# A loop over pairs of experts, written out as straight code

### What does this kernel compute?

```python
def expert(muW, gW, gqa, gqb, gs, uW, uqa, uqb, us, dW, dqa, dqb, ds, w):
    xe = x + w @ muW.T
    gate = jax.nn.silu(_fused_linear(xe, gW, gqa, gqb, gs, w))
    up = _fused_linear(xe, uW, uqa, uqb, us, w)
    return _fused_linear(gate * up, dW, dqa, dqb, ds, w)
...
outs = jax.vmap(expert, ...)(..., soft)
y = jnp.einsum('fth,tf->th', outs, scalar).reshape(b, s, h)
...
x = x + attn(xn) + ffn(xn)
```

### What does the change do?

The helper that all five engine programs use to go through the experts now emits each expert's steps in straight code, with the expert's number and every wait's value as constants. `expert`, `tile` and all steps are unchanged, and so is the alternation of the buffers: odd experts use buffer 1, even ones buffer 0.

```diff
@@ -745,11 +745,8 @@
         for t in range(B):
             tile(e, t, ws, first and t == 0, last)
 
-    expert(0, 0, first=True)
-    with eng.Fori(0, F // 2 - 1) as i:
-        expert(2 * i + 1, 1)
-        expert(2 * i + 2, 0)
-    expert(F - 1, 1, last=True)
+    for e in range(F):
+        expert(e, e % 2, first=e == 0, last=e == F - 1)
```

### What did one profiled run look like?

How to read it: one execution, slowest core, us unless ns; L and a number is a source line. 1 busy time by engine, 2 the same in 40 slices (tenths; PEclk the granted TensorE clock), 3 DMA queues, 4 the chain that set the end, 5 groups by cost and what they waited for, 6 DMA issues and landing times. The chain is left out here.

```text
span 1513.3 us, 25349 instructions
## 1 busy us (share of the span) xinstructions
PE 1332.3 (88%) x6528; PEld 890.0 (59%) x6528; DVE 1007.5 (67%) x2360; ACT 706.4 (47%) x1186; POOL 734.5 (49%) x774
## 2 busy tenths in 40 slices
PE   6886999588999999999999999989999999999855
PEld 4664777255566656566566655555666566665533
DVE  6876778556766776677667766666777667676433
ACT  3555445244444545455454554444445455544411
POOL 1334222246555556565455556555555565555524
PEclk9998999699999999999999999999999999999977
DMA  5776222223223333232332333223332232222235
GB/s 178 214 201 191 64 64 77 78 73 92 81 72 96 104 81 86 88 98 82 88 89 80 90 101 91 80 74 90 103 88 72 90 101 86 79 83 62 70 115 200
DMA packets 106987, 149.56 MB, mean 99 GB/s; under 512 B 17441, under 2 KB 55457, under 8 KB 105697
## 3 DMA queue, kind: packets, MB, share of 16 engines
q1 hardware_dynamic: 105696, 143.80, 32.2%
q0 software_dynamic: 1152, 4.19, 0.7%
HBM read 109.40 MB, written 38.14 MB: 97 GB/s over the span
## 5 line engine op out<-in xcount | busy, mean ns | idle before, releaser
L1304 POOL TENSOR_TENSOR h<-h,scalar_rep 128x512 f32<-128x512 f32 (+1 forms) x128 | 165.1, 1290 | 469.8 <-DVE h L1116 415.7
L1199 ACT ACTIVATE prob<-score_ps 128x512 f32<-128x512 f32 x256 | 152.7, 596 | 426.9 <-PE score_ps L1397 425.3
L1057 DVE CUSTOM_DVE_ANT_0 max_ps<-max_ps,causal_bf 128x128 f32<-128x128 f32 (+3 forms) x411 | 209.7, 510 | 125.0 <-PE max_ps L1382 119.1
L84 PE MATMUL expert_gu<-x_hi,expert_w 128*128 128x512 f32 x384 | 191.0, 498 | 7.1 <-issue 7.1
L1382 PE MATMUL max_ps<-k_stack,q_stack 96*128 96x128 bf16 (+3 forms) x411 | 132.1, 321 | 65.6 <-DVE row_max L1057 62.4
L1264 POOL TENSOR_TENSOR eh_lo<-h,eh_hi 128x512 fp32r<-128x512 f32 (+1 forms) x128 | 161.2, 1280 | 15.5 <-ACT eh_hi L1155 12.5
L85 PE MATMUL expert_gu<-x_lo,expert_w 128*128 128x512 f32 x384 | 154.9, 403 | 0.0
L1382 PEld LDWEIGHTS max_ps<-k_stack,q_stack 96*128 96x128 bf16 x411 | 40.3, 98 | 193.8 <-DVE row_max L1057 122.1
L86 PE MATMUL expert_gu<-x_hi,expert_w 128*128 128x512 f32 x384 | 154.2, 402 | 0.0
L1397 PE MATMUL score_ps<-q_stack,k_stack 99*128 99x512 bf16 (+3 forms) x512 | 123.6, 302 | 4.7 <-ACT prob L1202 2.8
L84 PE MATMUL expert_out<-eh_hi,expert_w 128*128 128x512 f32 x256 | 110.6, 432 | 2.9 <-DVE eh_lo L1022 1.5
(11 more groups left out here) (193 smaller groups left out, 3200.1 us busy)
## 6 DMA issues: line engine op xcount, KB each, us to landing
soft_rep<-sw_scr SPq DMA_DIRECT2D x128, 128.0 KB
scalar_rep<-sw_scr SPq DMA_DIRECT2D x64, 256.0 KB, 3.6
qk_scr<-qk_split SPq DMA_DIRECT2D x64, 192.0 KB, 2.7
v_scr<-v_tok SPq DMA_DIRECT2D x8, 1024.0 KB, 3.9
v_stack<-v_scr SPq DMA_DIRECT2D x32, 256.0 KB, 3.2
y_scr<-low SPq DMA_DIRECT2D x32, 256.0 KB, 2.1
q_stack<-qk_scr SPq DMA_DIRECT2D x64, 96.0 KB
k_stack<-qk_scr SPq DMA_DIRECT2D x64, 96.0 KB
```

What stands on the lines that cost most here:

```text
L84: nc.tensor.matmul(out, w_hi, x_hi, start=start, stop=False)
L1057: nc.vector.tensor_tensor_reduce(out=bank[:, 0:wd], in0=bank[:, 0:wd], in1=g["causal_bf"][:, TT - wd:TT], scale=1.0, scalar=NEG, op0=ALU.a ...
L1199: nc.scalar.activation(o, s_ps[:], ACT.Exp, scale=SCALE).then_inc(exped, 1)
L1304: nc.gpsimd.tensor_tensor(h[c][rows], h[c][rows], srep[rows], ALU.mult).then_inc(scaled, 1)
```

### What were the times without the change?

| | |
|---|---|
| time, median of 3 | 1518.46 us |
| the profiled execution's own time | 1515.03 us |
| its span | 1513.3 us |
| TensorE matmul busy | 1332.3 us (88%), 6528 instructions |
| VectorE busy | 1007.5 us (67%) |
| GpSimd busy | 734.5 us (49%) |
| ScalarE busy | 706.4 us (47%) |
| mean granted TensorE clock | 0.957 |
| instructions in the span | 25349 |
| queues that carry instructions | 54 packets, 0.88 MB and 85 packets, 0.69 MB |

### What was predicted before the run?

The prediction took TensorE to bound the experts' phase, 9 tenths busy or more in nearly every slice. Two jumps gave 9.5 us and register arithmetic nothing: 1518.5 - 9.5 = 1509.0 us, 8 times in 10 between 1504.5 and 1513.5.

### What happened to the run time?

Slower: a run takes 0.97% more time than it did.

The kernel after takes 1530.3 us (median of 6 runs, 1526.56 to 1543.11), the kernel before beside it 1517.49 us (6 runs, 1515.49 to 1519.22): a ratio of 1.0097, 95% interval 1.0056 to 1.0137. The change made the kernel slower by about 13 us. The profiled execution is the slowest of the six (1543.11 us), so its rows show more loss than the median. Further down, one of four executions of the kernel with GpSimd alone in straight code (1547.0 us) lies in the slow state, over 1.5% above the fastest of that kernel, and is left out of its times and its ratio.

What follows compares the result with a forecast made beforehand.

Steps and rivals of the forecast that it cites:

- Register arithmetic I put at nothing: In all engines' waits inside the loop: removing the register arithmetic behind them was taken to save nothing.
- they show no wait "<-issue": At experts 0 and 7, already straight code: no such wait appears, held against the fear of badly fetched straight code.
- the jumps are on the path: At the loop's two jumps back: TensorE idles 7.1 us in two waits, at most 3.6 us each; ScalarE about as much.
- the 9.5 us for the jumps: At the two seams with a jump: 4.73 us more at the first, the same taken for the second, 9.5 us together.
- the strongest way to the slower side: Straight code for six experts fetched worse, 4.7 us stall at each: 18.9 us more, 1537 us; slower by over 0.2%: 0.04.
- dips of the clock may fall differently: In the step after a seam's mix, which varies by some 3 us: part of the gain may be given back.

### Why was the prediction wrong?

The change was predicted to save 9.5 us, and made the kernel 12.8 us slower.

- **The main cause.** Without its register arithmetic GpSimd starts its subtractions on the low-rank parts about 0.16 us earlier (in most groups 0.20 us after VectorE's first small operation of the row-maximum split, instead of 0.36 us). That lets the subtractions hold two of VectorE's four operations of 0.17 us, for 1.30 and 1.12 us, where one was held for 1.26 us: in 27 of 32 groups, against 5 of 32 before. TensorE, which bounds the kernel, waits for the row maxima behind them, 81.1 us in all instead of 62.4, and the matmuls of probabilities by values that follow took 99.6 instead of 86.5 us, since more of them ran near the lower clock level. On a chip where the kernel before took 1510.16 us, it took 1524.17 us with GpSimd alone in straight code, 1494.74 us with every engine but GpSimd in straight code, and 1452.32 us with all in straight code and one wait more, which keeps GpSimd's subtractions behind the four small operations, so that none is held.
- **The step that failed: "Register arithmetic I put at nothing, since the steps inside the loop take no longer than those outside."** The term put at nothing was the largest of the sum. With the other engines' gain of 15.4 us (1494.74 against 1510.16 us), a net loss of 12.8 us puts its cost at 12.8 + 15.4 = 28 us, an estimate across two chips; with the other engines in the loop it measured 14 to 15 us. Why it is larger beside straight code, no run shows. A few tenths of a us on an engine that is busy half the time cost nothing by themselves, but they set when it meets another engine. And the trace of before already held the evidence: in expert 7, straight code, VectorE's second and fourth small operations took 1.30 and 1.12 us, and the interval behind its step 3, counted from 0, was 20.54 us, where it was 18.07 or 18.24 us for the experts inside the loop. The prediction read the intervals at the seams inside the loop, and said of experts 0 and 7 only that they show no wait "<-issue". A stall is not the only trace of a different timing.
- **Right: the jumps are on the path.** In the kernel before, two jumps back stalled TensorE for about 3.6 us each, and the step over one took 4.7 to 5.0 us longer. The stalls vanished as predicted. With the holds removed, straight code beats the loop by 17.5 us (1452.32 against 1469.77 us), of which 10.8 us are the jumps. So the 9.5 us for the jumps were about right, while the whole gain of straight code, 15.4 us on every engine but GpSimd and 17.5 us on all of them without holds, was well above them.
- **Also wrong: the strongest way to the slower side.** The prediction feared that six experts of straight code would be fetched badly. In the stretch where the loop had its two stalls, no wait "<-issue" appeared on TensorE's matmuls, and with four of five engine programs in straight code the kernel gained 15.4 us. Slower came by another road. The prediction's remark that dips of the clock may fall differently came closest to it, by chance and not by cause.
- **Why the runs of after scatter.** VectorE's second small operation and GpSimd's subtraction start 0.01 us apart (888.48 and 888.47 us). In four groups of the same execution only one operation was held; in one of them VectorE came first by 0.01 us (1145.77 and 1145.78 us). The runs after span 16.6 us, those before 3.7 us beside them (11.2 us on the second chip); with the subtractions ordered behind the small operations, 2.7 us. That the scatter comes from this race is my reading; no run changed it alone. Nor did a run hold the clock fixed, so how the 13 us divide between the longer waits and the lower clock is read from the traces only.

### What carries over to other kernels?

When a change makes an off-path engine start earlier, look at what the other engines do in the few tenths of a us around that start: a group of tiny operations whose durations jump from 0.17 to over 1.1 us while another engine works is being held, and its cost is the wait of whoever needs the last of them. Where such a chain feeds the bound engine, put the large operation behind it with a semaphore: one wait, on an engine with time to spare, gave 2.8% in the loop, and 3.9% together with straight code. And do not take two forms of code as equal in time because their stalls look alike; compare durations of the same instruction in both.

### What did the hardware show that I had not expected?

- An operation on 128x16 elements took 0.17 us or 1.12 to 1.32 us, by 0.01 us in its start against a GpSimd operation of 1.28 us. VectorE's operations that read PSUM ran beside GpSimd's subtractions without delay: in the kernel after, the 128x128 maximum into max_ps took 0.30 us during one as elsewhere, the 128x512 one 0.69 us against 0.70.
- TensorE's wait need not be long for the clock to fall behind it: at the seam of experts 3 and 4 in the kernel after, with one wait of 1.97 us, it had worked 2.33 of 4.30 us, and the next 4.00 us had a granted clock of 0.57; the 32 matmuls that take 2.36 us at full clock took 4.05. Behind such waits these matmuls took longer than 2.36 us 13 times in 19; behind the waits of 1.08 to 1.18 us of the kernel before, 0 times in 18; behind waits of 1.43 to 1.57 us, in the two kernels with the added wait, 6 times in 14.
- A jump back on one engine did not stall the others: with the jumps on GpSimd alone, GpSimd stood idle about 0.4 us longer at them, and the steps over them took 17.98 and 17.96 us, no longer than their neighbours' 17.95. On TensorE and ScalarE the same jumps came with 3.0 to 3.9 us of idle time; why GpSimd's is shorter, no run shows.
- The jump costs TensorE more than its stall: about 3.6 us of idle time became 4.7 to 5.5 us of step.
